# Four-layer graph network on 16 graphs: first batch's loads ahead of the weights' loads, weight preparation split among the first batch's layer-0 tasks, and separate task orders for the outer parts

**Trace summary.** The page is one execution under the profiler, slowest core; times in us unless marked ns, Lnnn a source line. Parts: engine busy times, 40 slices in busy tenths (PEclk is TensorE's granted clock), DMA queues, the critical chain, the costliest instruction groups (busy, mean ns, idle before and its releaser), DMA issues.

```text
span 2035.2 us, 46614 instructions
## 1 busy us (share of the span) xinstructions
PE 1862.0 (91%) x16542; PEld 1280.1 (63%) x16542; DVE 1471.9 (72%) x3724; ACT 1555.0 (76%) x3049; POOL 803.9 (40%) x733
## 2 busy tenths in 40 slices
PE   2377799999999999999999999999999999999766
PEld 2244567666666767666666767666666767666554
DVE  2547587887868687887868787787868787786722
ACT  1447698897979698797979788797979788797732
POOL 0113343534435343543535343443535343444321
PEclk8688899999999999999999999999999999999987
DMA  4016464656565565656565475656565475655630
GB/s 123 1 33 104 91 129 84 142 94 137 90 139 92 90 139 86 141 91 137 93 119 108 86 142 93 137 94 137 91 121 107 85 144 95 137 95 105 115 73 11
DMA packets 671988, 210.07 MB, mean 103 GB/s; under 512 B 634640, under 2 KB 654736, under 8 KB 671760
## 3 DMA queue, kind: packets, MB, share of 16 engines
q1 hardware_dynamic: 671760, 207.09, 52.9%
HBM read 47.62 MB, written 8.39 MB: 28 GB/s over the span
## 4 chain that ended last, share of the span: by engine, by line
PE 72%; DVE 12%; ACT 7%; issue 6%; POOL 1%; SPq 1%; DMA 1%; DVEq 0%; ACTq 0%; POOLq 0%
PE bank L1134 21%; PE psS L1254 7%; PE bank L1190 6%; PE psO L1272 6%; PE bank L1281 5%; PE bank L1334 5%; PE bank L1290 4%; PE bank L1208 3%; PE bank L1168 3%; ACT rows L710 2%; PE bank L1218 2%; DVE nbias L971 2%; DVE pieces L978 2%; PE bank L1159 2%; PE bank L1298 2%
## 5 line engine op out<-in xcount | busy, mean ns | idle before, releaser
L547 POOL TENSOR_TENSOR pieces<-rows,pieces 128x1024 f16<-128x1024 f32 x128 | 273.1, 2134 | 408.0 <-ACT pieces L723 407.9
L710 ACT ACTIVATE rows<-rows,nbias,escale 128x512 f32<-128x512 f32 x512 | 411.1, 805 | 15.1 <-DVE nbias L971 15.1
L964 DVE CUSTOM_DVE_ANT_0 rows<-psS,mbias 128x512 f32<-128x512 f32 x512 | 341.9, 685 | 61.7 <-PE psS L1254 34.1
L723 ACT ACTIVATE pieces<-rows 128x1024 f16<-128x1024 f32 x256 | 267.8, 1053 | 2.7
L1272 PEld LDWEIGHTS psO<-vs,pt 128*128 128x128 f16 x6144 | 208.9, 99 | 42.8 <-issue 19.1
L1272 PE MATMUL psO<-vs,pt 128*128 128x64 f16 x6144 | 217.6, 194 | 5.7 <-DVE orow L991 4.1
L1254 PE MATMUL psS<-qk 64*128 64x512 f16 x1536 | 211.3, 381 | 10.0 <-DVE smax L964 10.0
L1134 PE MATMUL bank<-cols,wqks 128*128 128x512 f16 x768 | 187.3, 388 | 3.2 <-DVE cols L949 3.2
L541 POOL TENSOR_TENSOR th<-th,adjb 128x512 f32<-128x512 f32 x64 | 91.6, 1441 | 223.6 <-ACT th L740 223.6
L978 DVE TENSOR_TENSOR pieces<-rows,pieces 128x1024 f16<-128x1024 f32 x128 | 156.1, 1219 | 17.4 <-ACT pieces L723 17.4
L565 POOL TENSOR_TENSOR th<-th,adjb 128x512 f32<-128x512 f32 x64 | 86.9, 1361 | 126.3 <-ACT th L774 126.3
(11 more groups left out here) (183 smaller groups left out, 4133.7 us busy)
## 6 DMA issues: line engine op xcount, KB each, us to landing
rbuf<-in_adj_dram SPq DMA_DIRECT2D x16, 1024.0 KB, 6.3
adjb<-in_adj_dram SPq DMA_DIRECT2D x64, 256.0 KB, 3.6
xs<-in_x_dram SPq DMA_DIRECT2D x16, 512.0 KB, 4.7
pt<-pieces SPq DMA_TRANSPOSE x512, 3.2
out_dram<-hb SPq DMA_DIRECT2D x16, 512.0 KB, 3.2
th<-in_L_gnn_W_dram SPq DMA_DIRECT2D x2, 512.0 KB, 5.3
adjb<-in_L_gnn_W_qkv_dram SPq DMA_DIRECT2D x4, 256.0 KB, 6.7
mrow<-in_nodemask_dram SPq DMA_DIRECT2D x16, 64.0 KB, 7.1
```

The costliest lines, as they stand in the source:

```text
L547: pool.tensor_tensor(pieces[:, n % PIECE_SLOTS, 1], rows[:, n % ROW_SLOTS], pieces[:, n % PIECE_SLOTS, 0], ALU.subtract).then_inc(low_done ...
L710: act.activation(rows[:, slot, e, :], rows[:, slot, e, :], ACT.Exp, bias=nbias[:, slot, e:e + 1], scale=escale[:, b.slot, t:t + 1], accum_ ...
L723: act.activation(pieces[:, n % PIECE_SLOTS, 0], rows[:, n % ROW_SLOTS], ACT.Copy).then_inc(high_done, 1)
L964: dve.tensor_tensor_reduce(rows[:, slot, e, :], psS[b.nth(2 * PAIR_TILES, g) % 3][:], mbias[:, b.slot], 1.0, -3.4e38, ALU.add, ALU.max, sm ...
```

**Old kernel.**

| | us |
| --- | --- |
| median of 3 runs | 2030.4 (2025.99 to 2030.63) |
| the profiled execution, its own time | 2036.9 |
| span of its trace | 2035.2 |
| TensorE matmul busy | 1862.0 (91%) |
| ScalarE busy | 1555.0 (76%) |
| VectorE busy | 1471.9 (72%) |
| GpSimd busy | 803.9 (40%) |
| share of the chain that ended last: PE / DVE / ACT | 72% / 12% / 7% |

**Reference program.**

```python
h = jnp.maximum(_layernorm(x, axis=-1), 0.0)
x = x + _L0_gnn_ref(h, adj, ...)          # stage F
h = jnp.maximum(_layernorm(x, axis=-1), 0.0)
x = x + _L1_gnn_ref(h, nodemask, adj, adj, W_qkv, W_out, b_out)   # stage A, and the start of B
h = jnp.maximum(_layernorm(x, axis=-1), 0.0)
x = x + _L2_gnn_ref(h, adj, w, a)         # stage B
h = jnp.maximum(_layernorm(x, axis=-1), 0.0)
x = x + _L3_gnn_ref(h, adj, W)            # stage B

# L0: a hypergraph convolution (W1, b1), relu, layer norm, a second one (W2, b2)
H = (adj != 0).astype(x.dtype); w = adj.reshape(N, -1)[:, :C]
Dn = 1 / einsum('nce,ne->nc', H, w); Be = 1 / H.sum(axis=1)
m = Be[:, :, None] * jnp.einsum('nce,nch->neh', H, xw)      # xw = x @ W.T
out = Dn[:, :, None] * jnp.einsum('nce,neh->nch', H, m) + b
# L1: 8 heads of 64
attn = softmax(masked dots) * 0.33 + 0.33 * adj + 0.33 * jnp.exp(-dist)   # both are adj
out = (attn @ v) @ W_out + b_out
# L2
y = x @ w; s = y @ a; A = leaky(tanh((s_i + s_j) / 8.0) * 8.0)
A = exp(A) * adj; A = A / A.sum(-1) * adj.sum(-1); out = A @ x @ w
# L3
out = relu(concatenate([x, adj @ x / max(deg, EPS)], axis=2) @ W.T)
```

**Modification.**

- The loads of batch 0 (adjacency, mask, x) are issued first, those of the weights behind them. The weight of the output product waits in another buffer (pt), since hrow is now in use.
- The weight preparation is cut into functions which the first tasks of batch 0 call: turning, copying and the maxima ahead of m(0), the spread of the maxima, the scales and the pieces of W1 at u(0), the high pieces of the others ahead of ln1_apply and their low pieces ahead of z(0). It uses the banks psS in place of the shared banks. Five of the eight maxima no longer wait for the copies.
- The product of W1 waits for one weight's pieces, the first q and k for all.
- In all batches dinv1 is computed by ScalarE in u(0), not by VectorE in dn, and zscale and gmask are computed in ln1_apply, not in mask.
- The strings "FA" and "AB" become different from "FAB", which stays.

```diff
 
 ORDER = {
     "FA": {
-        "sp": ("JJJJXTXTTTTTTTTTTTTTTTOOBOO"),
-        "pool": ("KWKKKGFWFBWWBBWBBFWBWWFOOFOO"),
-        "act": ("VVVEEQHEEVQJHQJJEEHEEJFEFGEFHHFFEQEZHQFEEQHFFFBZZZFBBEEHFEEBBBBHBFBEEBHEFBFFBEHEEFHF"
-                "FFFEEHEEHFFBFFBEFEBHFFEFEBHBBBFOFOFOFFO"),
-        "dve": ("VMMVIMMIVQMMLVIQMMQMKIBMKFIKLFBFBMBMBKBFBLIMBMQBFIMQMFQFFFFFFNLIMMFIBMBMFBMBBBIMLIMF"
-                "BBBMBFFFFFIFFFMNMBLBBBBIBMMIBBBMLMFFMMFIFIBNFBFFLFFFFFFFFFFNBFBBFBBBBBFF"),
-        "pe": ("VVSVSQSVQJSQJBSJKKJKSFFBPFFBKBFQPSZQQSFPPFSFFZZZFBBSFPSBBBBBSFPPSFFFPBBBPSBFPFFFSPFF"
-                "FSFBPFBFPFFBBFFFFBBPPBPFBBFBFF"),
+        "sp": ("XBXTTJTTTTTTTTTTTTTTOOOJJJO"),
+        "pool": ("GBKWWFWFWWBFWWWFOOBBBOOBKFKK"),
+        "act": ("BJQBGFEEVHEQEBFHEEBZHQVEEQHEEVBFHVBEEBJFBBQHFQEZEZEEFFEFFHHBBZFBFBEHEBEHFFEEFFHFEFFF"
+                "FEHFEEFHEFEFBEEHHFBFFFEEHJFOFFOBFFOOJBB"),
+        "dve": ("FBMKMBBIMQBMIMMLVIMQMFIMMVQBBBILQMMVIFMVMLMQBMIBFMBBBBBQIKMFNBFIFKBFFFFFLBMFMIFMMFLI"
+                "FFBFFFBFBFBFBBBMMBMBNLIMIMMMBIFBMKBFIFLFMMINFBFFFLBBBFFFFFFBFFFBBBNFFFFB"),
+        "pe": ("BQBBBSBFFSVSQJKZSVBBSBQQBVFSVFSQSPPFQSPZZPFFBFFZSFFPSBBBFFFPFBBPSJKJPSSPBPFFBFFBSPBF"
...
     "AB": {
...
+        "sp": ("JJJJTXTTTTTTTTTTTTTTTOOBXOO"),
+        "pool": ("GWKKKFWKWBWWBBWBBBWWOOFOOFFF"),
+        "act": ("VFVFEEFQHEVEQFHJFVEFJFQEHEEJHQEEHEEFQJHEFEHEZFFEFQFHFFBZEEFBBFHEEBBFBFEBFFHFBEBBZHEE"
+                "HFFBFFZEBEHEGEEHEHBBBEEBHBBBFOFOOFOFFFF"),
+        "dve": ("MFMIVFMVMFIMMQLVQFMIMIMVMFFKQIFBLKMMMMBBIIQLQMKFMBBILKBMBFBFFFBMNIFMMFMIMQFBFIBBFLFB"
+                "FFBBFMFMFFFFBFFFIBNBMLBFMFMIFFMFFFBMMBBILBFFBFBIBBBNMMLBIBFBNFBFBBBBBBFF"),
+        "pe": ("VFFSVSQSVQFJFSFJVQSBKJPSFFKQSBJQPBSKPKBFSFFFFFPFFFZFFFQFZFPSSBFPBBBBFBPFBSFSZPFFBSBZ"
+                "PFSPBFBPSFPBPBBBBFBFFPPFBPBFBB"),
...
-        wofull = hrow[:]
+        wofull = pt[:, 0].rearrange("p i e j n -> p (i e j n)").bitcast(F32).rearrange("p (n d) -> p n d", n=PAIRS)
...
+            def load_weights():
+
+                sp.dma_start(yz[:, 0:HD, 0:D], W1.rearrange("(t p) d -> p t d", p=P)).then_inc(s_wload, 16)
...
                 sp.dma_start(xs[:, b.index % 3], x[b.index].rearrange("(t p) d -> p t d", p=P)).then_inc(x_in, 16)
+                if not b.before().exists():
+                    load_weights()
...
+                if not b.before().exists():
+                    pool.wait_ge(s_wload, 16 * 17)
...
+            def copy_weights():
...
+                for n, tile in enumerate(weight_tiles):
+                    act.wait_ge(s_wturn, n + 1)
+                    width = tile.shape[-1]
+                    act.activation(tile, psS[n % 2][:, 0:width], ACT.Copy).then_inc(s_wcopy, 1)
+
+                for f in range(FD):
+                    act.wait_ge(s_wvo, f + 1)
+                    act.activation(wvofull[:, f, :], psS[f][:, 0:D], ACT.Copy).then_inc(s_wcopy, 1)
+
+            def first_weight():
+
                 act.wait_ge(s_wscale, 15)
-                act.activation(high, full, ACT.Copy, scale=wscale[:, group:group + 1]).then_inc(s_whigh, 1)
+                act.activation(w1s[:, 0], w1full, ACT.Copy, scale=wscale[:, 0:1]).then_inc(s_whigh, 1)
+
+            def other_weights():
+
+                for high, full, group in ((wqks[:, 0], qkfull, 1), (wvs[:, 0], vfull, 1),
+                                          (w3s[:, 0], w3full, 2), (wo[:, 0], wofull, 3), (wvo[:, 0], wvofull, 4),
+                                          (wy[:, 0, :, 0:D], wfull, 5), (wy[:, 0, :, D:D + 1], wacol[:].unsqueeze(2), 6)):
+                    act.wait_ge(s_wscale, 15)
+                    act.activation(high, full, ACT.Copy, scale=wscale[:, group:group + 1]).then_inc(s_whigh, 1)
 
             def mask(b):
 
+                if not b.before().exists():
+                    act.wait_ge(s_const, 8)
...
-                act.activation(zscale[:, b.slot], mcol8[:], ACT.Copy, scale=wmix[:, 0:1]).then_inc(mask_done, 1)
-                if b.before(3).exists():
-                    act.wait_ge(by_dve["gz"], b.before(3).nth(4, 4))
-                act.activation(gmask[:, b.index % 3], mcol8[:], ACT.Copy, scale=wmix[:, 1:2]).then_inc(mask_done, 1)
...
             def m(b, t):
 
+                if t == 0 and not b.before().exists():
+                    copy_weights()
                 act.wait_ge(binv_done, b.nth(8, 2 * t + 2))
...
             def u(b, f):
+                if f == 0 and not b.before().exists():
+                    first_weight()
+                if f == 0:
+                    act.wait_ge(by_dve["dn"], b.nth(1, 1))
+                    act.activation(dinv1[:], dinv[:], ACT.Copy, scale=wback[:, 0:1]).then_inc(dinv_done, 1)
                 act.wait_ge(ready["u"], b.nth(2, f + 1))
...
             def ln1_apply(b):
+                if not b.before().exists():
+                    other_weights()
+                act.activation(zscale[:, b.slot], mcol8[:], ACT.Copy, scale=wmix[:, 0:1]).then_inc(mask_done, 1)
+                if b.before(3).exists():
+                    act.wait_ge(by_dve["gz"], b.before(3).nth(4, 4))
+                act.activation(gmask[:, b.index % 3], mcol8[:], ACT.Copy, scale=wmix[:, 1:2]).then_inc(mask_done, 1)
                 act.wait_ge(ln_scale["ln1"], b.nth(4, 4))
                 for t in range(NT):
...
+            def weight_maxima():
+
+                dve.wait_ge(s_wload, 16 * 17)
+                for f in range(FD):
+                    dve.tensor_tensor_reduce(hb[:, f, :], wfull[:, f, :], arow, 1.0, 0.0, ALU.mult, ALU.add,
+                                             wacol[:, f:f + 1]).then_inc(s_wa, 1)
+                dve.wait_ge(s_wa, FD)
+                dve.wait_ge(s_const, 8)
+                for target, full in ((wmax[:, 1, 0:1], qkfull), (wmax[:, 1, 1:2], vfull), (wmax[:, 3, 0:1], wofull),
+                                     (wmax[:, 5, 0:1], wfull), (wmax[:, 6, 0:1], wacol[:])):
+                    dve.tensor_reduce(target, full, AXES[len(full.shape) - 1], ALU.max,
+                                      apply_absolute_value=True).then_inc(s_wmax, 1)
+                dve.wait_ge(s_wcopy, FD + HD + 2 * FD + PAIRS + FD)
+                for target, full in ((wmax[:, 0, 0:1], w1full), (wmax[:, 2, 0:1], w3full), (wmax[:, 4, 0:1], wvofull)):
+                    dve.tensor_reduce(target, full, AXES[len(full.shape) - 1], ALU.max,
+                                      apply_absolute_value=True).then_inc(s_wmax, 1)
+                dve.wait_ge(s_wmax, 8)
+                dve.tensor_tensor(wmax[:, 1, 0:1], wmax[:, 1, 0:1], wmax[:, 1, 1:2], ALU.max).then_inc(s_wmax, 1)
+                dve.wait_ge(s_wmax, 9)
+                for group in range(7):
+                    dve.tensor_scalar(hb[:, group % NT, group // NT * P:(group // NT + 1) * P], ident[:], wmax[:, group, 0:1], None, ALU.mult).then_inc(s_wmax, 1)
+
+            def weight_scales():
+
+                dve.wait_ge(s_wturn, FD + HD + 2 * FD + PAIRS + 1)
+                dve.tensor_reduce(wpow[:, 0:4], psS[2][:].rearrange("p (g n) -> p g n", g=4), AX_X, ALU.max)\
                     .then_inc(s_wscale, 1)
+                dve.tensor_reduce(wpow[:, 4:7], psS[0][:, 0:3 * P].rearrange("p (g n) -> p g n", g=3), AX_X, ALU.max)\
+                    .then_inc(s_wscale, 1)
+                dve.wait_ge(s_wscale, 2)
+                dve.tensor_scalar(wpow[:], wpow[:], SMALLEST, None, ALU.max).then_inc(s_wscale, 1)
...
+                dve.wait_ge(s_whigh, 1)
+                dve.scalar_tensor_tensor(w1s[:, 1], w1full, wscale[:, 0:1], w1s[:, 0], ALU.mult, ALU.subtract).then_inc(s_wlow, 1)
+
+            def weight_lows():
+
+                for n, (parts_, full, group) in enumerate(((wqks, qkfull, 1), (wvs, vfull, 1),
+                                                           (w3s, w3full, 2), (wo, wofull, 3), (wvo, wvofull, 4),
+                                                           (wy[:, :, :, 0:D], wfull, 5),
+                                                           (wy[:, :, :, D:D + 1], wacol[:].unsqueeze(2), 6))):
+                    dve.wait_ge(s_whigh, n + 2)
+                    dve.scalar_tensor_tensor(parts_[:, 1], full, wscale[:, group:group + 1], parts_[:, 0], ALU.mult,
+                                             ALU.subtract).then_inc(s_wlow, 1)
+                dve.wait_ge(s_wlow, 8)
+                dve.tensor_copy(wrep[:], wy[:, :, :, D:D + 1].to_broadcast([P, 2, FD, P])).then_inc(s_wlow, 1)
...
-                dve.tensor_scalar(dinv[:], kept, 1.0, None, ALU.mult)
-                dve.tensor_scalar(dinv1[:], kept, wback[:, 0:1], None, ALU.mult).then_inc(by_dve["dn"], 1)
+                dve.tensor_scalar(dinv[:], kept, 1.0, None, ALU.mult).then_inc(by_dve["dn"], 1)
...
             def m(b, t):
 
+                if t == 0 and not b.before().exists():
+                    weight_maxima()
...
             def w1(b, t):
                 dve.wait_ge(ready["w1"], b.nth(4, t + 1))
```

(172 more changed lines are left out.)

**Outcome.** Change in run time: -1.8%.

| | before | after |
| --- | --- | --- |
| median, us | 2030.36 | 1992.91 (1991.16 to 1996.28, 4 runs) |
| ratio | | 0.9822, interval 0.9804 to 0.9841 |
| the same on the second occasion | 2030.65 | 1995.85, ratio 0.9815, interval 0.9792 to 0.9838 |
| span of the profiled execution | 2035.2 | 1989.4 |

A forecast was written before the change was run, and what follows sets the result against it. TensorE bounds the long middle, hardly touched; the start is one serial chain. 32 us saved there, less 4 and 1 to 2, nets 27; with 6 for the orders, 33 less: 1997 us, range 1984 to 2008.

The forecast's parts named there:

- the start of the program: Serial chain up to the product with W1: each step cut comes off the end, 32 us saved, 27 us net.
- the weights land later, but batch 0's first tasks fit in that wait: At the start: weights land at about 27 to 28 us; hmat, the turned H and the first norm run meanwhile.
- scales and W1's pieces hide beside the product u, the other pieces go elsewhere: Ahead of the product with W1: scales and W1's pieces are made beside 11 us of other work; product starts near 56.5.
- the term of 11 us: Ahead of the product with W1: an estimated 11 us for the evictions of m, two u products and their pieces.
- the other high pieces give 4 us back at the first norm: ScalarE ahead of the norm's application: seven high pieces take 6.8 us where it idled 3.0, so 4 us given back.
- the orders, taken as one gain of 6 us: Outer parts: new orders can fill holes such as 10.6 us of TensorE idle; 6 us together, the least certain term.
- 1 to 2 us in all for the small operation in every batch: Every batch: the small ScalarE operation may cost 1 to 2 us in all.
- The strongest way to the other side: Parts 1 and 16: new orders make stages A and B stand behind one another, over 30 us together, ending about 2040.

**Why the prediction was right.**

The prediction said 1997 us (1984 to 2008), from three terms: about 32 us off the start up to the product with W1, 4 given back at the first norm, and 6 won by the new orders; 1 to 2 us were allowed for small operations. The kernel took 1992.91 us, 37 less than before (ratio 0.9822, 0.9804 to 0.9841) and not 33. Below, h1(0) and h1(1) are the ends of h1, the last norm of stage F, of batches 0 and 1.

- **The main cause is the start of the program, a serial chain in which no engine is full.** With the new start and the old orders of tasks the kernel took 2000.57 us against 2030.65 (ratio 0.9854, 0.9830 to 0.9878), which is 30 us of the whole; 27 were predicted (32, less the 4 given back, less 1 to 2 for a small operation). In the traces h1(0) comes 31.0 us earlier, and part 1 is shorter by another 3.7 even under its old order (105.5 us from h1(0) to h1(1) for 109.2, at a granted clock of 0.89 for 0.85). That second gain was no term of the prediction.
- **The step "the weights land later, but batch 0's first tasks fit in that wait" was right.** The weights landed at 27.3 us in place of 22.5, as forecast (27 to 28), and hmat, the turned H, the norm and h0 were done by 22 us. With the weights loaded first again, these tasks stood in the chain ahead of the copies of the weights, and the product with W1 started at 65.3 us and not at 54.2. In whole time the new load order is worth 4 to 11 us: with the old one the kernel took 2002.21 us (ratio 0.9844 to the kernel before), against 1989.39 beside it for a kernel with the new load order and the old, cheaper order of parts 16 and 17.
- **The step "scales and W1's pieces hide beside the product u, the other pieces go elsewhere" was right.** From the landing of the weights to the product with W1 it took 88.44 - 22.53 = 65.9 us before and 54.16 - 27.29 = 26.9 after. The product started at 54.16 us; 56.5 was predicted. Of the 2.3 us between them 1.4 are the term of 11 us for what follows the diagonals of the largest values (the evictions of m, the products u and their pieces), which took 9.6, and 0.6 the turning and copying, 12.6 for 13.2. With the whole preparation done in one piece ahead of m, the kernel took 2005.17 us (ratio 0.9858), so the division is worth 7 to 14 us. The two undone parts don't make up all 30: the rest, 5 us at the least, was not taken apart. In the chain, 5.1 us are the five maxima that left it (8.05 us for eight, 2.95 for three).
- **The step "the other high pieces give 4 us back at the first norm" was right, and a cost beside it was left out.** The lead over the kernel before was 94.62 - 62.02 = 32.6 us ahead of these pieces and 98.27 - 69.45 = 28.8 behind them, at the norm's application: 3.8 us. The low pieces cost the chain nothing. Another 1.7 us went inside the product with W1 just ahead: the same 12 matmuls took 4.46 us at a granted clock of 0.62 where they had taken 2.78 at 1.00. The product with W2 then won 2.4 back, 7.19 us at 1.00 for 9.59 at 0.75, so that the lead is 31.5 at h1(0). TensorE's two levels are 1.2 and 2.4 GHz; the prediction had no term for either.
- **The step that was mis-sized is the orders, taken as one gain of 6 us.** They are two terms of opposite sign. The new order of parts 0 and 1 shortens part 1 by 12.6 us (from h1(0) to h1(1), 105.5 with the old order and 92.9 with the new one, on the same start): TensorE's idle time falls by 8 us and its busy time by nearly 5, at a granted clock of 0.96 for 0.89. The new order of parts 16 and 17 lengthens part 16 by 2 to 5 us (99.0 to 102.0 against 97.3 to 97.6 from the end of batch 14's attention products to that of batch 15's): TensorE waits 5.3 us for a norm of batch 14 where it waited 2.3, and 3.4 more for what that norm feeds. Its idle time there is 12.8 to 13.0 us with the new order and 8.4 to 11.3 with the old one; against the kernel before, 1.5 of the 4.4 us are idle time and 2.9 a lower granted clock, 0.93 for 0.98. The prediction pointed to the 10.6 us of idle time near the end as what the new orders could fill; that stretch got no fuller. With both orders old, the whole was 4.7 us slower by the medians and 7.4 by the profiled executions. That this is near the 6 is luck: a gain that was larger and a loss that was not foreseen.
- **The step "1 to 2 us in all for the small operation in every batch" agrees with the traces.** The median step of a batch is 114.72 to 114.75 us in all seven traces with the moved operations and 114.62 before; 14 steps make 1.4 to 1.8 us. Which of them it is, or whether it is one of them, was not tried.
- **The strongest way to the other side**, attention and the last stage one behind the other in parts 1 and 16 at over 30 us, did not come. Part 1 got shorter, and the few us that part 16 got longer are waits and clock.

On the clock: TensorE was granted a mean of 0.81 of full speed in the 45 us of single-batch work from the product with W1 to h1(0), where it was busy 24.9 us, and 1.00 in the full stretches of the middle; in part 1 the fuller order went with the higher clock. The Trainium skill, "TensorE: Matmul & The Clock Gate", Part 1, says that "the default state is throttled, and activity releases the throttle"; the traces agree, and by that rule a hole costs twice, as idle time and in the matmuls behind it.

**What to carry to other kernels.**

In a long pipeline that is full in the middle, nearly every us cut from a serial start comes off the end (here 31 us at the end of the first batch's first stage and 30 of the whole): load first what the first tasks need, let the weights arrive under them, and make of each weight only what the next step reads, leaving the rest for engines that wait anyway. Parts of a pipeline that hold fewer stages want an order of their own, but judge each by itself: here one gave 12.6 us and the other took 2 to 5, and leaving the second out gave 1989.39 us (ratio 0.9781), the fastest of the kernels timed here. Landmarks such as the end of one task per batch show in which part a difference of spans lies; busy and idle time of the same matmuls in that part then tell the waits from the clock.

**What the runs showed of the hardware that was not expected.**

The same code at the start, from the landing of the weights to h1(0), the end of batch 0's last norm of stage F, took 71.5 us in one execution and 76.3 in another. One pair of weight blocks was turned in 0.45 us in the changed kernel, and the 16 matmuls behind them took 3.73,

```profile
31.16 0.45 PE psS L1151 x2
35.71 3.73 PE psS L1156 x16
```

and in 0.70 us and 4.97 in a run whose only edit was the old order of parts 16 and 17, far behind:

```profile
32.05 0.70 PE psS L1151 x2
37.86 4.97 PE psS L1156 x16
```

The difference is the clock, though the mean clock of the views is 1.00 in both. The traces' own records of the granted clock begin with a stretch at full clock, at 30.8 us in the one and at 40.4 in the other, and the views count the time ahead of the first record as 1.00. In the changed kernel the pair turned at 30.00 us still took 0.70 and all from 31.16 on took 0.45; in the other all pairs took 0.70. So TensorE was, by these durations, at the lower of its levels up to the first record, and the higher one came 3.5 us after the turning began in one execution and 12.2 us after it in the other, with the same instructions. Why it came so much later is not shown. The product with W2 of batch 0 (32 matmuls) took 7.19 us in the one, at a granted clock of 1.00, and 9.44 in the other, at 0.76.

The whole time goes the same way: the execution with the quick start was the shortest of the four of its kernel (1991.16 us, median 1992.91), and the one with the slow start the longest of the five of its own (1992.75, median 1989.39). The three other runs that left the start's code alone agree: two with a quick start were the shortest of their kernel, one with a slow start the longest. A part of the spread of 3 to 9 us between executions of one changed kernel thus seems to lie in the thinly filled start, and differences below that are read better from landmarks of a stretch than from whole times.
